# Top-2 expert layer: order of the weight loads in the expert blocks, and size of the first routing chunks

### What is the reference?

```python
def _moe_forward(x, gate_w, gate_b, w1, b1, w2, b2, sw1, sb1, sw2, sb2):
    xf = x.reshape(-1, h)                                    # 8192 tokens x 128, after a layer norm
    scores = jax.nn.sigmoid(xf @ gate_w.T + gate_b)          # 8 experts
    top_scores, top_idx = jax.lax.top_k(scores, 2)
    top_scores = top_scores / (top_scores.sum(-1, keepdims=True) + 1e-06)
    comb = (jax.nn.one_hot(top_idx, E, dtype=xf.dtype) * top_scores[..., None]).sum(1)
    hdn = jax.nn.gelu(jnp.einsum('th,ehf->etf', xf, w1) + b1[:, None, :], approximate=False)
    y = jnp.einsum('etf,efh->eth', hdn, w2) + b2[:, None, :] # 128 -> 512 -> 128, per expert
    routed = jnp.einsum('te,eth->th', comb, y)
    shared = (jax.nn.gelu(xf @ sw1 + sb1, approximate=False) @ sw2 + sb2) * 0.1
    return (routed + shared).reshape(b, s, h)

x = x + 0.5 * _moe_forward(_layernorm(x), ...)
```

### What does the change do?

In the loop over expert blocks, `load_w2(j + 2)`, which waited for `down` of the block itself, becomes `load_w2(j + 1)`, which waits for `down` of the block before. It still follows `load_w1(j + 2)` and `load_rows(j + 3)` of the same turn. The first four sequences are routed in chunks of 1, 1 and 2, and the others in chunks of 4 as before; buffers and slots are cut to the chunk's size. The first two chunks share one wait for their logits. GpSimd computes `rstd` for six chunks, three of them between scatters.

```diff
-    CHUNKS = B // CH
+    CHUNKS = ((0, 1), (1, 1), (2, 2), (4, 4), (8, 4), (12, 4))
...
                         load_rows(j + 3)
-                    if j + 2 < BLOCKS:
-                        wait_apart(sp, y_ready, n + 1, passed)
-                        load_w2(j + 2)
+                    if j and j + 1 < BLOCKS:
+                        wait_apart(sp, y_ready, n, passed)
+                        load_w2(j + 1)
...
                 rstd_of(0)
                 rstd_of(1)
+                rstd_of(2)
                 wait_apart(pool, rows_zeroed, ZERO_STORES * 16, passed)
                 scatter(0)
-                rstd_of(2)
                 scatter(1)
                 rstd_of(3)
                 scatter(2)
+                rstd_of(4)
                 scatter(3)
+                rstd_of(5)
+                scatter(4)
+                scatter(5)
...
                 pe.wait_ge(const_done, 1)
-                route(0)
-                route(1)
+                route_tokens(0)
+                route_tokens(1)
+                route_ranks(0)
+                route_ranks(1)
+                for k in (2, 3):
+                    route_tokens(k)
+                    route_ranks(k)
                 transpose(0)
                 for n in range(UNITS):
                     if n in (CH, 2 * CH):
-                        route(n // CH + 1)
+                        route_tokens(n // CH + 3)
+                        route_ranks(n // CH + 3)
                     unit(n)
...
-                    dve.wait_ge(logits_ready, (ch + 1) * CH)
+                    dve.wait_ge(logits_ready, max(first + nb, CHUNKS[1][0] + CHUNKS[1][1]))
...
                 chunk_stats(0)
+                chunk_stats(1)
+                norm(0)
+                norm(1)
+                chunk_stats(2)
                 route(0)
-                chunk_stats(2)
                 route(1)
-                chunk_stats(3)
+                for k in (2, 3):
+                    norm(k)
+                    chunk_stats(k + 1)
+                    route(k)
+                chunk_stats(5)
                 x_low(0)
```

More of the change, by code:

```diff
@@ L654, in block_of, with tile_rows, chunk_rows, tiles_of @@
             return n - B if n >= B else None
[L656 to L662, removed]
+        def tile_rows(b, t):
+            return rows[:, b // CH % 2, b % CH * TILES + t]
+        def chunk_rows(k):
+            first, nb = CHUNKS[k]
+            return rows[:, first // CH % 2, first % CH * TILES:(first % CH + nb) * TILES]
+        def tiles_of(k):
+            first, nb = CHUNKS[k]
+            return slice(first * TILES, (first + nb) * TILES)
+        def assigned_before(b):
+            k = max(k for k, (first, _) in enumerate(CHUNKS) if first <= b)
+            return k if k >= 2 else 0
+        def scatters_of(group):
+            return (group // 2 + 1) * (16 * 2 * N)
         with nc.Block() as block:
@@ L730, in _, with rstd_of, scatter @@
                 pool.wait_ge(const_done, 1)
[L732 to L738, removed]
-                        .then_inc(rstd_done, 1)
[L741 to L745, removed]
+                def rstd_of(k):
+                    own, n = tiles_of(k), CHUNKS[k][1] * TILES
+                    wait_apart(pool, mv_done, k + 1, passed)
+                    if k:
+                        pool.wait_ge(rstd_done, k)
+                    pool.tensor_scalar(var[:, 0:n], mv[:, own, 1], EPS, None, ALU.add).then_inc(var_done, 1)
+                    pool.wait_ge(var_done, k + 1)
+                    pool.tensor_tensor(rstd[:, own], var[:, 0:n], minus_half[:, 0:n], ALU.pow)\
+                        .then_inc(rstd_done, 1)
+                def scatter(k):
+                    first, nb = CHUNKS[k]
+                    wait_apart(pool, slots_done, k + 1, passed)
+                    wait_apart(pool, copies_done, first + nb + k + 1, passed)
+                    wait_apart(pool, share_done, k + 1, passed)
+                    for t in range(nb * TILES):
                         for i in range(2):
@@ L748, in scatter @@
                                 out=expert_rows, out_offset=bass.IndirectOffsetOnAxis(
-                                    ap=slots[:, ch * N + t, i:i + 1], axis=0),
-                                in_=chunk_rows(ch)[:, t, i, :], in_offset=None).then_inc(scattered[ch % 2], 16)
+                                    ap=slots[:, first * TILES + t, i:i + 1], axis=0),
+                                in_=chunk_rows(k)[:, t, i, :], in_offset=None).then_inc(scattered[first // CH % 2], 16)
                 rstd_of(0)
                 rstd_of(1)
+                rstd_of(2)
                 wait_apart(pool, rows_zeroed, ZERO_STORES * 16, passed)
                 scatter(0)
-                rstd_of(2)
                 scatter(1)
@@ L781, in route_transpose @@
                     for t in range(TILES):
-                        last = pe.transpose(tr_ps[:, t * P:(t + 1) * P],
-                                            chunk_rows(b // CH)[:, b % CH * TILES + t, 0, 2:ROW], ident[:])
+                        last = pe.transpose(tr_ps[:, t * P:(t + 1) * P], tile_rows(b, t)[:, 0, 2:ROW], ident[:])
                     last.then_inc(tr_ready, 1)
@@ L793, in route_logits, with route_tokens, route_ranks @@
                     last.then_inc(logits_ready, 1)
[L795 to L804, removed]
+                def route_tokens(k):
+                    first, nb = CHUNKS[k]
+                    route_transpose(first)
+                    for b in range(first, first + nb):
+                        if b + 1 < first + nb:
                             route_transpose(b + 1)
                         route_logits(b)
-                    route_ranks(ch)
+                def route_ranks(k):
+                    n = CHUNKS[k][1] * TILES * EXPERTS
+                    pe.wait_ge(chosen_done, k + 1)
+                    wait_from(pe, place_done, k)
+                    own = chosen[:].rearrange("p t e -> p (t e)")[:, 0:n]
+                    pe.matmul(rank_ps[:, 0:n], before_me[:], own, start=True, stop=True)
+                    pe.matmul(total_ps[:, 0:n], all_ones[:], own, start=True, stop=True).then_inc(rank_ready, 1)
                 def transpose(n):
@@ L814, in transpose @@
                     for t in range(TILES):
-                        src = xr[j % 3][:, t, 2:ROW] if j is not None else \
-                            chunk_rows(n // CH)[:, n % CH * TILES + t, 0, 2:ROW]
+                        src = xr[j % 3][:, t, 2:ROW] if j is not None else tile_rows(n, t)[:, 0, 2:ROW]
                         last = pe.transpose(t_ps[:, t * P:(t + 1) * P], src, ident[:])
@@ L880, in _, with route_tokens @@
                 act.wait_ge(loaded, all_loaded)
-                def route(ch):
-                    for b in range(ch * CH, (ch + 1) * CH):
+                def route_tokens(k):
+                    first, nb = CHUNKS[k]
+                    for b in range(first, first + nb):
                         act.wait_ge(tr_ready, b + 1)
@@ L886, in route, with route_scores @@
                         act.copy(xnT[b % 2][:], tr_ps[:]).then_inc(xnT_done, 1)
[L887 to L892, removed]
+                        own = chunk_rows(k)[:, (b - first) * TILES:(b - first + 1) * TILES]
+                        act.copy(own[:, :, 1, 2:ROW], own[:, :, 0, 2:ROW]).then_inc(copies_done, 1)
+                def route_scores(k):
+                    n = CHUNKS[k][1] * TILES
+                    act.copy(chunk_rows(k)[:, :, :, 1], ids[:, tiles_of(k), :]).then_inc(copies_done, 1)
+                    act.wait_ge(top_done, k + 1)
+                    act.activation(neg_exp[:, 0:n], top[:, 0:n, 0:2], ACT.Exp, scale=-1.0).then_inc(neg_exp_done, 1)
                 def x_high(n):
@@ L918, in add_bias @@
                     act.activation(yT[:], y_ps[:], ACT.Identity, bias=own[:, C:C + 1], scale=1.0).then_inc(yT_done, 1)
-                route(0)
-                route(1)
+                route_tokens(0)
+                route_tokens(1)
+                route_scores(0)
+                route_scores(1)
+                for k in (2, 3):
+                    route_tokens(k)
+                    route_scores(k)
                 x_high(0)
@@ L924, in _ @@
                     if n in (CH, 2 * CH):
-                        route(n // CH + 1)
+                        route_tokens(n // CH + 3)
+                        route_scores(n // CH + 3)
                     for c in range(C):
@@ L935, in _, with chunk_stats @@
             def _(dve):
[L936 to L940, removed]
+                def chunk_stats(k):
+                    first, n = CHUNKS[k][0], CHUNKS[k][1] * TILES
+                    if k:
+                        dve.wait_ge(mv_done, k)
+                    for t in range(n):
+                        last = dve.bn_stats(stats[:, t * 6:(t + 1) * 6], tile_at(x, first + t // TILES, t % TILES))
@@ L941, in chunk_stats @@
                     last.then_inc(stats_done, 1)
```

(124 more changed lines are left out.)

19 lines of the change are left out of this document (1 added, 18 removed).

### What does the profiler show before the change?

One profiled execution on the slowest core, in us unless ns is written; L12 is line 12 of the kernel. 1 busy time (PEld: TensorE's weight loads), 2 busy tenths in 40 slices (PEclk: granted clock), 3 DMA queues, 4 the chain that ended last, 5 costly groups with the idle time before them and its releaser, 6 DMA issues. The chain is left out here.

```text
span 3874.0 us, 77325 instructions
## 1 busy us (share of the span) xinstructions
PE 3140.6 (81%) x22852; PEld 2325.5 (60%) x22852; DVE 2758.2 (71%) x7915; ACT 2170.0 (56%) x3154; POOL 884.2 (23%) x949
## 2 busy tenths in 40 slices
PE   7994669958988454988888888998889897588883
PEld 6882348856777332655665555666556565566773
DVE  7888978877666563776777666777777775676664
ACT  3431124425666323776777766777777774356662
POOL 2223421137455410000000000000000000574554
PEclk9996679967999776998989888999998998689997
DMA  9102000012366577999999999999999995124666
GB/s 389 70 4 99 0 12 0 0 35 70 112 215 214 185 215 250 344 331 312 315 326 325 310 317 324 333 341 325 320 328 326 336 344 200 39 71 128 213 209 214
DMA packets 261721, 823.43 MB, mean 213 GB/s; under 512 B 50416, under 2 KB 85248, under 8 KB 225152
## 3 DMA queue, kind: packets, MB, share of 16 engines
q1 hardware_dynamic: 243200, 781.48, 60.8%
q0 software_dynamic: 18176, 37.52, 2.7%
HBM read 434.02 MB, written 384.83 MB: 211 GB/s over the span
## 5 line engine op out<-in xcount | busy, mean ns | idle before, releaser
L1920 DVE CUSTOM_DVE_ANT_0 rel_score<-rel_s,rel_score 128x512 f32<-128x512 f32 x1024 | 702.7, 686 | 465.9 <-PE rel_s L1801 246.8
L1877 ACT ACTIVATE rel_score<-rel_score,rel_neg_max 128x512 f32<-128x512 f32 x1024 | 735.7, 724 | 256.6 <-DVE rel_neg_max L1920 251.1
L1870 ACT COPY rel_padded<-rel_u 128x1024 f32<-128x1024 f32 x512 | 516.1, 1008 | 233.2 <-PE rel_u L1792 230.6
L1928 DVE COPY rel_probsT<-rel_tps 128x512 f32<-128x512 f32 x896 | 616.4, 688 | 32.3 <-PE rel_tps L1811 31.2
L1811 PE MATMUL rel_tps<-all_ident,rel_score 128*128 128x128 f32 x4096 | 594.5, 291 | 0.2 <-ACT rel_score L1877 0.2
L1827 PE MATMUL rel_o<-rel_probsT,rel_values 128*9 128x128 f32 x8192 | 576.8, 284 | 15.4 <-issue 15.4
L1811 PEld LDWEIGHTS rel_tps<-all_ident,rel_score 128*128 128x128 f32 x4096 | 466.4, 147 | 175.7 <-issue 166.2
L1801 PE MATMUL rel_s<-rel_keys,rel_queries 32*128 32x512 f32 x1024 | 363.8, 522 | 162.2 <-DVE rel_neg_max L1920 96.7
L1792 PE MATMUL rel_u<-rel_pos,rel_queries 32*128 32x512 f32 x1024 | 439.1, 487 | 40.9 <-DMA rel_keys<-k_scratch 24.1
L1827 PEld LDWEIGHTS rel_o<-rel_probsT,rel_values 128*9 128x9 f32 x8192 | 367.9, 93 | 162.2 <-issue 105.8
L1765 POOL COPY rel_values<-attv_v_all 128x128 f32 (+1 forms) x64 | 18.6, 293 | 1647.6 <-PE rel_o L1827 1647.6
(11 more groups left out here) (349 smaller groups left out, 5634.4 us busy)
## 6 DMA issues: line engine op xcount, KB each, us to landing
shift_scratch<-rel_padded SPq DMA_DIRECT2D x256, 1026.0 KB, 13.3
rel_score<-shift_scratch SPq DMA_DIRECT2D x512, 512.0 KB, 13.9
moe1a_w<-w_rows_scratch SPq DMA_DIRECT2D x78, 512.0 KB, 4.1
moe1b_w<-w_rows_scratch SPq DMA_DIRECT2D x78, 512.0 KB, 4.2
expert_rows_scratch<-moe0a_zeros SPq DMA_DIRECT2D x24, 1397.5 KB, 36.3
q_scratch<-qkv_q_parts SPq DMA_DIRECT2D x48, 256.0 KB, 2.9
k_scratch<-qkv_k_parts SPq DMA_DIRECT2D x48, 256.0 KB, 3.5
rel_queries<-q_scratch SPq DMA_DIRECT2D x256, 48.0 KB
```

The source lines that it names most:

```text
L1870: act.copy(padded[m % 2][c][:, 2 * half:2 * half + 2, 1:PAD_W], u_ps[:].rearrange("p (r e) -> p r e", r=2)).then_inc(u_copied, 1)
L1877: act.activation(rows, rows, ACT.Exp, bias=neg_max[:, s % 4 * 2 + c:s % 4 * 2 + c + 1], scale=-1.0).then_inc(p_done, 1)
L1920: dve.tensor_tensor_reduce(rows, s_ps[c][:], rows, 1.0, 3.0e38, ALU.add, ALU.min, accum_out=neg_max[:, s % 4 * 2 + c:s % 4 * 2 + c + 1])\
L1928: dve.tensor_copy(probsT[s % 2][c][:], t_ps[c][:]).then_inc(t_copied[c], 1)
```

### How long did it take before?

| What | Value |
|---|---|
| median of 3 runs | 3863.18 us |
| profiled execution | 3875.82 us, span 3874.0 us |
| busy share of the span: TensorE, VectorE, ScalarE, GpSimd | 81%, 71%, 56%, 23% |
| mean granted clock of TensorE, share of full speed | 0.885 |
| scatters of `moe1a`, first to last start | 832.8 to 1004.2 us |
| scatters of `moe1b`, first to last start | 3339.6 to 3512.1 us |
| longest wait of TensorE for rows of an expert block, `moe1a` | 6.8 us |
| the same, `moe1b` | 9.3 us |
| first matmul of shared unit 0 in `moe1b` | 3369.79 us |

### What was predicted before the run?

The prediction took TensorE to bound the passes in the expert blocks, with stalls ahead of up. It summed 3863 - 55.5 (stalls) - 3 (clock) + 13.5 (late start) to about 3818 us, range 3800 to 3838 us.

### Faster or slower?

Faster: a run takes 1.4% less time than it did.

The changed kernel takes 3813.89 us (median of 4 runs, 3794.34 to 3827.3) against 3862.36 us before (3855.96 to 3870.43): a ratio of 0.9855, 95% interval 0.9823 to 0.9887, some 48 us less. That is within 5 us of the forecast, but two errors in it cancel.

What follows compares the result with a forecast made beforehand.

Steps and rivals of the forecast that it cites:

- the one named: Expert blocks: TensorE stalls ahead of up because w1 is issued late, behind a w2 load that waits for a down's end.
- 55.5 us: Expert blocks of both passes: TensorE's waits ahead of up, 28.4 and 27.1 us, nearly all of which should go.
- 3 more for the clock: Expert blocks: some 3 us more should go, since the clock no longer falls after long stalls.
- The late start of the shared units: Ahead of the expert blocks: eight sequences pass four serial routings instead of two, so unit 0 starts about 15 us later.
- 8 and 5.5: First expert block, first and second pass: cost in us of the late start beyond TensorE's spare 6.8 and 9.3 us.
- the earlier scatters gain nothing: Routing ahead of the expert blocks: scatters start some 7 us earlier but gain nothing, since they no longer end last.

### Why was the prediction right, and where it was not?

The time, 3813.89 us, came out 4 us under the forecast of 3818. The cause was the one named; that the number is so close is luck, as two errors cancel. **The main cause of the gain is that the load of a block's first-layer weights (w1) no longer stands directly behind that of the second-layer weights (w2), so the stall of TensorE ahead of up, the first-layer matmuls, is gone.** With the new order of the loads alone the two passes took 970.3 us instead of 1042.2, and the kernel 0.9798 of its time before; with the small chunks alone, under the old order of loads, the waits for weights stayed at 40.7 and 40.1 us.

**The size of the stall was misjudged: 55.5 us and 3 more for the clock were to go, and the stretches of the expert blocks became 37.0 and 40.7 us shorter, 77.7 together (74.4 with the new order of the loads alone).** The term of the sum that was mis-sized is the 55.5 us, the wait in the matmul rows, 28.4 and 27.1 us. The rows of the weight loads ahead of the same matmuls show the stall at 42.1 and 39.9 us in the kernel before (total us, times, longest):

```profile
PEld moe1b_h L830 <- issue: 42.1, 34, 2.9
```

```profile
PEld moe1a_h L830 <- issue: 39.9, 32, 2.2
```

82 us of such waits went and 77.7 us came back. The stall in the block at 3672.7 us, which the matmul row shows as 1.74 us, is 2.15 us in the row of its weight loads:

```profile
3672.69 1.22 PEld L830 LDWEIGHTS moe1b_h<-moe1b_x_parts,moe1b_w 128*128 128x128 f32 x6 [2.15 <-issue]
```

So part of a stall lies inside what the matmul rows count as busy: in the first pass's blocks TensorE was busy 258.65 us before (1010 to 1296 us) and 249.00 after (1014 to 1263 us) for nearly the same matmuls (1237 and 1235). What the clock gave back has no price of its own: in the blocks the granted clock rose from 0.99 to 1.00. The Trainium skill, "Perfetto Trace Analysis", section "Summary: the profiler window per engine type", says that a TensorE row ends at an estimated end; the 258.65 and 249.00 us for the same work agree.

**How the stall arose was half right.** The forecast held that w1 stood behind a w2 load that waits for down, the second-layer matmuls, and that going out one down (2.96 us) earlier would cure it. The first half is what counts. With w1 held until after down as before, but sent ahead of w2, the waits were 4.5 and 2.1 us, so the earlier release is mostly spare. What counted most was the moment of issue: w1 then went out 0.8 us after the end of that down and not 2.0, and these 1.2 us are as long as the mean stall of a block (1.1 us). Swapping the 4 KB bias, which goes out 0.5 us behind w1, ahead of it in the old order left 36.6 and 36.5 us of waits: the bias's place is not the main cause.

**The late start of the shared units was seen rightly, its price was not.** With the eight sequences ahead of the shared units routed in four turns instead of two, the first unit was to start 15 us later; it starts 12.9 us later in the second pass. The stretch ahead of the expert blocks became 3.3 and 3.4 us longer, where 8 and 5.5 were forecast. Even these cost nothing in the sum: with large chunks and the new loads TensorE idled 10.8 us at the first rows of a block in the second pass, and then ran at a granted clock of 0.50 for about 3 us. With the new loads the passes take 971.2 us with small chunks and 970.3 without. That the earlier scatters gain nothing was right: the first starts 7.7 us earlier in the pass and the last at the same moment, 203.9 us into it.

**A loss outside the passes was missed altogether.** The forecast left all other stages as they were, a term put at nothing; they took 14.1 us more in the profiled execution. With the small chunks alone the kernel was slower, at 1.0047 (1.0025 to 1.0069), though its passes were 2.5 us shorter; the new loads alone measured 0.9798 of the time before, the whole change 0.9855, with intervals that overlap. The extra matmuls and waits of the smaller chunks, 23 instructions in the trace, move TensorE's later code, and in the attention loop a gap moved from the matmuls `rel_o`, where it cost 15.4 us, to the transposes `rel_tps`, where it costs some 39; VectorE's wait for these transposes grew from 31.2 to 67.3 us. Four idle matmuls and some waits, 20 instructions, put into the kernel with the new loads alone brought the same gap (33.4 us ahead of `rel_tps`, none ahead of `rel_o`) and its ratio was 0.9876 instead of 0.9798. The gap moved ahead by 23 and by 20 instructions, so its place is that of TensorE's code. That it is the fetching of code is shown by the trace: in the changed kernel each of the 13 gaps ends 1.3 to 1.9 us after a packet of 16 KB on the instruction queue has ended. Why the gap is longer at its new place is not shown. The Trainium skill, "Runtime: NRT & Kernel Launch", section "Instruction fetch mechanics", says that engines fetch code in blocks, that crossing a boundary is mostly hidden and that a taken branch whose target is not at hand breaks the prefetch. The gaps that follow each of the 13 jumps agree with the last point. The crossing that comes soon after a jump is not hidden here: it is the second gap, of 15.4 to some 39 us in all, beside 62.9 to 67.4 us ahead of `rel_s` right at the jump. How much of the 14.1 us this explains stays open, since attention differed by 25 us between single executions of two kernels with the same TensorE code (1766 and 1741 us).

So the forecast of 45 us less came out as 48.5, by two errors that happen to cancel: in the traces the passes gained 71 us and not 45, and the rest gave some 14 us back.

### What carries over to other kernels?

Where one queue carries several loads in a fixed order, put each load where its own buffer comes free, and keep a large load that is needed late from going out just ahead of one that is needed soon; then look whether the short lead that is left still covers the landing. Read a stall of TensorE from its weight-load rows, not from the matmul rows, and check what a shorter wait does to the clock behind it. A change that adds instructions to one engine can move a later loop across a boundary of its code: compare the waits without a releaser, and the packets of the instruction queue beside them, in stages whose text did not change, before a gain or a loss is put down to the change itself.

### What did the runs show of the hardware?

- The place of code: 20 instructions (4 fp32 matmuls and extra waits) added to TensorE's program some 600 us ahead of a loop moved a gap inside it ahead by 20 instructions, from 69 to 49 behind the jump. It went from 10 pieces and 17.2 us in all to 13 pieces and 33.4 us; 23 added instructions moved it by 23.
- Code is fetched over the DMA: in the changed kernel the 13 gaps right after the loop's jumps (66.0 us in all) and the 13 second ones (some 39 us) end 1.3 to 1.9 us after a packet of 16 KB on the queue of kind "instruction" has ended, in a stage with a DMA share of 0.95.
- A load issued first delays the next load of the same queue: behind w2, w1 went out 2.0 us after the end of the down that released w2; released by that down itself and ahead of w2, it went out 0.8 us after it.
- An unchanged stage with a DMA share of 0.95 to 0.96 took 1764, 1766 and 1741 us in three executions with TensorE's code in the same place. Two single executions of a kernel with such a stage can't settle a difference of 0.5%.
